# Cross-attention values three steps behind the scores, with three buffers of weights, and a reordered batch end

## The edit

- The values of step k - 3, not k - 2, stand around the scores of step k. `pr` has three buffers in place of two; for its room a pad is made smaller, and so is the scratch for dynamic DMA.
- A batch's last three value steps come as six parts in the order (57,0), (58,1), (57,1), (58,0), (59,1), (59,0), which changes halves twice. Before, the last two came as four parts, with two drains and with two projections of the next batch in the middle; those projections now follow. One semaphore that counts parts replaces the two for halves and steps.
- In the last batch the first tile of the output projection and the splitting of the linear layer's weights stand behind the last values; before, they stood ahead of them.
- In pass 0 a step (j = 6) takes two maxima in place of one. The two copies that spread a reciprocal over partitions stand in two steps. The copies of the first queries are issued at the first key projection of chunk 1, before at its last one.

```diff
@@ -190,7 +190,7 @@
...
 HID_AT = 192
-HID_PAD = 1408
+HID_PAD = 384
 EDGE = -(-KV2 // 2 * S2 // P)
@@ -841,6 +841,16 @@
...
 UNITS2 = 4 * len(BLOCKS)
+LAG = 3
+
+
+TAIL = ((0, 0), (1, 1), (0, 1), (1, 0), (2, 1), (2, 0))
+ORDER = [(k, i) for k in range(STEPS - LAG) for i in range(2)] + [(STEPS - LAG + k, i) for k, i in TAIL]
+
+
+def parts_until(steps):
+
+    return 2 * max((n + 1 for n, (k, _) in enumerate(ORDER) if k < steps), default=0)
@@ -883,20 +893,20 @@
...
             left = [("max", p + 1, i) for i in range(UNITS2) if p + 1 < PASSES]
-        n = (2 if j < 2 else 1) if p == 0 else 0 if j == 0 else 1 + (j in twice)
+        n = 1 + (j < 2 or j == 6) if p == 0 else 0 if j == 0 else 1 + (j in twice)
         units, left = left[:n], left[n:]
-        before, behind = [[("pv", k - 2, i)] * (k >= 2) for i in range(2)]
+        before, behind = [[("pv", k - LAG, i)] * (k >= LAG) for i in range(2)]
         scores = [("scores", k)]
-        s += scores + before + units + behind if j == 2 else before + scores + behind + units
+        s += scores + before + units + behind if j == LAG else before + scores + behind + units
         if p in (1, 2) and j < 2:
...
             s += [("sums", 2 * (p - 1) + j // 7)]
-        if p and j in (5, 8):
-            s += [("spread", 2 * (p - 1) + j // 8)]
+        if p and j in (5, 6, 8, 9):
+            s += [("spread", 2 * (p - 1) + j // 8, (j + j // 8) % 2 ^ 1)]
         if p == 3 and j in (2, 3):
@@ -912,16 +922,16 @@
...
-    tail = [("pv", k, i) for k in (STEPS - 2, STEPS - 1) for i in range(2)]
-    ends = [(what, n) for n in (OUTS - 2, OUTS - 1) for what in ("sums", "spread")]
+    tail = [("pv", k, i) for k, i in ORDER[-len(TAIL):]]
+    ends = [(*what[:1], n, *what[1:]) for n in (OUTS - 2, OUTS - 1) for what in (("sums",), ("spread", 0), ("spread", 1))]
     s = [(x, 0) for x in projection_steps(False)]
...
         if b + 1 == B:
-            return s + [(x, b) for x in body + [("first_rows",)] + tail + ends if x[-1] != "next"]
+            return s + [(x, b) for x in body + tail + [("weights",), ("first_rows",)] + ends if x[-1] != "next"]
         s += [(x[:-1], b + 1) if x[-1] == "next" else (x, b) for x in body]
         head = projection_steps(True)
-        s += [(x, b) for x in tail[:2]] + [(x, b + 1) for x in head[:2]] + [(x, b) for x in tail[2:]]
+        s += [(x, b) for x in tail] + [(x, b + 1) for x in head[:2]]
         for i, x in enumerate(ends):
@@ -963,7 +973,7 @@
...
         pr_mem = nc.sbuf_base
-        pr = sb("b_pr", [P, 2, 2, 2 * BANK], F32R)
+        pr = sb("b_pr", [P, LAG, 2, 2 * BANK], F32R)
         mx = sb("b_mx", [P, 2, 2, 4, len(BLOCKS)])
@@ -1018,10 +1028,10 @@
...
         s_made, exp_done = sem("b_s_made", STEPS), sem("b_exp_done", STEPS, 1)
-        p_hi, pv_half, pv_done = sem("b_p_hi", STEPS), sem("b_pv_half", 2 * STEPS), sem("b_pv_done", STEPS)
+        p_hi, pv_part = sem("b_p_hi", STEPS), sem("b_pv_part", 4 * STEPS)
         p_lo = sem("b_p_lo", STEPS, 2)
         o_out = [sem(f"b_o_out{s}", PASSES) for s in range(2)]
-        columns, recips, recs_made, spread = (sem(f"b_{k}", OUTS) for k in ("columns", "recips", "recs_made", "spread"))
+        columns, recips, recs_made, spread = (sem(f"b_{k}", OUTS * n) for k, n in (("columns", 1), ("recips", 1), ("recs_made", 1), ("spread", 2)))
         y_made = sem("b_y_made", OUTS, 2)
@@ -1090,15 +1100,15 @@
...
             act.wait_ge(exp_done.sem, exp_done.at(b, k + 1))
-            if k >= 2:
-                act.wait_ge(pv_done.sem, pv_done.at(b, k - 1))
-            act.activation(pr[0:rows, k % 2, HI, :], pf[0:rows, k % 2, :], ACT.Copy).then_inc(p_hi.sem, 1)
+            if k >= LAG:
+                act.wait_ge(pv_part.sem, pv_part.at(b, parts_until(k - LAG + 1)))
+            act.activation(pr[0:rows, k % LAG, HI, :], pf[0:rows, k % 2, :], ACT.Copy).then_inc(p_hi.sem, 1)
...
             e.wait_ge(p_hi.sem, p_hi.at(b, k + 1))
-            e.tensor_tensor(pr[0:rows, k % 2, LO, at], pf[0:rows, k % 2, at], f(pr[0:rows, k % 2, HI, at]),
+            e.tensor_tensor(pr[0:rows, k % LAG, LO, at], pf[0:rows, k % 2, at], f(pr[0:rows, k % LAG, HI, at]),
                             ALU.subtract).then_inc(done.sem, 1)
@@ -1137,7 +1147,7 @@
...
                 if b:
-                    sp.wait_ge(pv_done.sem, pv_done.at(b, 0))
+                    sp.wait_ge(pv_part.sem, pv_part.at(b, parts_until(0)))
                 sp.wait_ge(q_hi.sem, q_hi.at(b, 2))
@@ -1187,9 +1197,9 @@
...
                     what, j, i = proj[arg[0]]
+                    if (what, j, i) == ("k", 1, 0):
+                        first_queries(b)
                     if (what, i) == ("k", KTILES - 1) and (j % 2 or j == NCH - 1):
-                        if j == 1:
-                            first_queries(b)
                         sp.wait_ge(kv_hi.sem, kv_hi.at(b, arg[0] + 1))
@@ -1202,7 +1212,7 @@
...
                     sp.dma_start(lw[:], lora_w).then_inc(lw_in, 16)
-                elif kind == "spread":
+                elif kind == "spread" and arg[1] == 1:
                     n = arg[0]
@@ -1324,7 +1334,9 @@
...
                 p, t = divmod(k, NT2)
-                if part == 0:
+                n = ORDER.index((k, part))
+                first, crossed = (k, 1 - part) not in ORDER[:n], n and sum(ORDER[n]) % 2 != sum(ORDER[n - 1]) % 2
+                if first:
                     pe.wait_ge(p_hi.sem, p_hi.at(b, k + 1))
@@ -1334,19 +1346,17 @@
...
                             pe.wait_ge(s.sem, s.at(b, p))
-                else:
-
-                    pe.wait_ge(pv_half.sem, pv_half.at(b, 2 * (k + 1)))
+                if crossed:
+
+                    pe.wait_ge(pv_part.sem, pv_part.at(b, 2 * n))
                 for i, (a, m) in enumerate(PARTS):
...
                         mm = pe.matmul(sum_of(s), v[side(r), slot(2 * (p // 2) + s), a, t, :],
-                                       pr[side(r), k % 2, m, s * BANK:(s + 1) * BANK],
-                                       start=t == 0 and part == 0 and i == 0, stop=t == NT2 - 1 and part == 1 and i == 2)
-                        if part == 0 and i == 2:
-                            mm.then_inc(pv_half.sem, 1)
-                if part == 1:
-                    mm.then_inc(pv_done.sem, 1)
+                                       pr[side(r), k % LAG, m, s * BANK:(s + 1) * BANK],
+                                       start=t == 0 and first and i == 0, stop=t == NT2 - 1 and not first and i == 2)
+                        if i == 2:
+                            mm.then_inc(pv_part.sem, 1)
@@ -1475,19 +1485,19 @@
...
                     high_part(act, b, arg[0])
-                    if b == END:
-                        for c in range(C):
-                            act.wait_ge(w_sum, c + 1)
-                            act.activation(ws[:, HI, c, :], wt[:, c, :], ACT.Copy).then_inc(w_hi, 1)
+                elif kind == "weights":
+                    for c in range(C):
+                        act.wait_ge(w_sum, c + 1)
+                        act.activation(ws[:, HI, c, :], wt[:, c, :], ACT.Copy).then_inc(w_hi, 1)
                 elif kind == "wo2":
...
                     act.wait_ge(late_in.sem, 16 * len(last_loads))
-                    act.wait_ge(pv_done.sem, pv_done.at(b, 2 * NT2))
+                    act.wait_ge(pv_part.sem, pv_part.at(b, parts_until(2 * NT2)))
                     act.activation(wo_s[:, k, HI, :], woraw[:, k, :], ACT.Copy).then_inc(wo_hi, 1)
...
                     n = 2 * (k // NT2)
-                    act.wait_ge(pv_done.sem, pv_done.at(b, k + 1))
+                    act.wait_ge(pv_part.sem, pv_part.at(b, parts_until(k + 1)))
                     act.wait_ge(y_made.sem, y_made.at(b, n - 1))
@@ -1495,11 +1505,9 @@
...
-                    n = arg[0]
+                    n, i = arg
                     act.wait_ge(recs_made.sem, recs_made.at(b, n + 1))
-                    for i in range(32, HD2, 32):
-                        s = act.activation(recs[i:i + 32, :], recs[0:32, :], ACT.Copy)
-                    s.then_inc(spread.sem, 1)
+                    act.activation(recs[32 * (i + 1):32 * (i + 2), :], recs[0:32, :], ACT.Copy).then_inc(spread.sem, 1)
@@ -1584,14 +1592,14 @@
...
                     low_part(dve, b, arg[0] - (kind == "scores"), slice(0, 2 * BANK), p_lo)
-                    if kind == "split" and b == END:
-                        for c in range(C):
-                            dve.wait_ge(w_full, c + 1)
-                            dve.tensor_tensor(wt[:, c, :], ps_w[c % 2], wt[:, c, :], ALU.add).then_inc(w_sum, 1)
+                elif kind == "weights":
+                    for c in range(C):
+                        dve.wait_ge(w_full, c + 1)
+                        dve.tensor_tensor(wt[:, c, :], ps_w[c % 2], wt[:, c, :], ALU.add).then_inc(w_sum, 1)
                 elif kind == "pv" and arg[0] % NT2 == NT2 - 1 and arg[1] == 1:
...
                     n = 2 * (k // NT2) + 1
```

(10 more changed lines are left out.)

## What the kernel has to compute

```python
# per batch: 1601 context rows + 256 latents = 1857 keys, 16 query heads of 96, 4 key heads
hidden = jnp.concatenate([context, latents], axis=1)
q = (latents @ Wq.T).reshape(b, q_len, H, HD)
k = (hidden @ Wk.T).reshape(b, s_len, KV, HD)
v = (hidden @ Wv.T).reshape(b, s_len, KV, HD)
...
scores = jnp.einsum('bkgqd,bksd->bkgqs', q, k) * scale
attn = jax.nn.softmax(scores.astype(jnp.float32), axis=-1).astype(q.dtype)
out = jnp.einsum('bkgqs,bksd->bkgqd', attn, v)
...
return out @ Wo.T
```

## The kernel as it stood

| | |
|---|---|
| median of 3 runs | 1940.89 us (1939.85 to 1945.45) |
| profiled execution | 1940.37 us, span 1938.6 us, granted clock 0.993 |
| TensorE busy | 1825.4 us, 94% of the span, 12264 matmuls |
| VectorE busy | 1239.1 us, 64% |
| ScalarE busy | 1155.5 us, 60% |
| GpSimd busy | 733.8 us, 38% |
| DMA | 103.36 MB, mean 53 GB/s |

### Profiler output for the unedited kernel

How to read it: one execution, slowest core, us unless ns; L and a number is a source line. 1 busy time by engine, 2 the same in 40 slices (tenths; PEclk the granted TensorE clock), 3 DMA queues, 4 the chain that set the end, 5 groups by cost and what they waited for, 6 DMA issues and landing times.

```text
span 1938.6 us, 33969 instructions
## 1 busy us (share of the span) xinstructions
PE 1825.4 (94%) x12264; PEld 1521.8 (79%) x12264; DVE 1239.1 (64%) x2225; ACT 1155.5 (60%) x2000; POOL 733.8 (38%) x760
## 2 busy tenths in 40 slices
PE   7999999999999999999999999899999899998998
PEld 5888888888888788777779777688777697776676
DVE  5766666666667504777746777546777557776455
ACT  6766666666666624467664566753676744667521
POOL 5766767757776604012203022221122130123531
PEclk8999999999999999999999999999999999999999
DMA  4101100101002244201104000123011035000220
GB/s 170 28 28 28 54 26 28 37 18 54 27 27 88 105 183 125 62 12 31 31 9 130 16 20 28 32 62 86 1 31 31 20 85 180 12 15 9 85 84 33
DMA packets 69842, 103.36 MB, mean 53 GB/s; under 512 B 10324, under 2 KB 48596, under 8 KB 68952
## 3 DMA queue, kind: packets, MB, share of 16 engines
q1 hardware_dynamic: 69720, 101.69, 17.2%
HBM read 69.58 MB, written 20.99 MB: 47 GB/s over the span
## 4 chain that ended last, share of the span: by engine, by line
PE 40%; DVE 12%; ACT 4%; issue 4%; SPq 1%; DMA 1%; POOL 1%; ACTq 0%; DVEq 0%; POOLq 0%
PE b_o_ps L1343 12%; PE b_s L1321 10%; DVE b_pr L1101 5%; DVE b_mx L1571 5%; PE b_m L1368 3%; PE b_s L1257 3%; PE b_o_ps L1261 3%; PE b_m L1288 2%; PE b_s L1261 2%; PE b_o_ps L1257 2%; ACT b_pr L1095 2%; PE b_m L1280 1%; ACT b_pf L1475 1%; PE b_o_ps L1392 1%; DVE b_recs L1603 1%
## 5 line engine op out<-in xcount | busy, mean ns | idle before, releaser
L1343 PE MATMUL b_o_ps<-b_pr,b_v 64*97 64x512 f32 x2880 | 422.3, 397 | 57.4 <-DVE b_pr L1101 55.7
L1101 DVE TENSOR_TENSOR b_pr<-b_pf,b_pr 128x1024 fp32r<-128x1024 f32 (+1 forms) x240 | 307.8, 1283 | 171.3 <-ACT b_pr L1095 171.3
L1343 PEld LDWEIGHTS b_o_ps<-b_pr,b_v 64*97 64x97 f32 x2880 | 251.5, 160 | 152.3 <-issue 94.9
L1475 ACT ACTIVATE b_pf<-b_s 128x1024 f32<-128x1024 f32 (+1 forms) x240 | 246.0, 1025 | 206.9 <-PE b_s L1321 198.2
L1321 PE MATMUL b_s<-b_q,b_kx 64*128 64x512 f32 (+2 forms) x2400 | 325.5, 393 | 6.2 <-issue 2.6
L1571 DVE TENSOR_REDUCE b_mx<-b_m 128x2 f32<-128x1024 f32 (+1 forms) x256 | 282.1, 1120 | 69.7 <-PE b_m L1288 67.3
L1321 PEld LDWEIGHTS b_s<-b_q,b_kx 64*128 64x128 f32 (+2 forms) x2400 | 240.3, 181 | 54.3 <-ACT b_pf L1475 15.1
L453 PE MATMUL a_ring<-a_xt,w_a 128*128 128x512 f32 x1128 | 277.5, 397 | 0.0
L1095 ACT ACTIVATE b_pr<-b_pf 128x1024 fp32r<-128x1024 f32 (+1 forms) x240 | 254.3, 1059 | 20.5 <-PE b_o_ps L1343 14.4
L453 PEld LDWEIGHTS a_ring<-a_xt,w_a 128*128 128x128 f32 x1128 | 207.9, 190 | 40.8
L509 PE MATMUL a_ring<-a_wo,a_y 128*128 128x512 f32 x768 | 192.8, 400 | 1.3 <-DVE a_y L732 1.3
(11 more groups left out here) (157 smaller groups left out, 2951.8 us busy)
## 6 DMA issues: line engine op xcount, KB each, us to landing
hraw<-in_ctx_t SPq DMA_DIRECT2D x92, 128.0 KB, 2.3
raw_a<-in_w_qkv SPq DMA_DIRECT2D x30, 384.0 KB, 3.2
raw_a<-in_w_o SPq DMA_DIRECT2D x32, 256.0 KB, 2.9
queries<-a_q SPq DMA_DIRECT2D x24, 256.0 KB, 2.0
attended<-b_y SPq DMA_DIRECT2D x32, 192.0 KB, 2.1
y_first<-attended SPq DMA_DIRECT2D x4, 1536.0 KB, 7.0
x_t<-a_xt SPq DMA_DIRECT2D x2, 2048.0 KB, 8.4
b_qraw<-queries SPq DMA_DIRECT2D x32, 128.0 KB, 2.8
```

Of the source, the lines that this page charges most:

```text
L1101: e.tensor_tensor(pr[0:rows, k % 2, LO, at], pf[0:rows, k % 2, at], f(pr[0:rows, k % 2, HI, at]), ALU.subtract).then_inc(done.sem, 1)
L1343: mm = pe.matmul(sum_of(s), v[side(r), slot(2 * (p // 2) + s), a, t, :], pr[side(r), k % 2, m, s * BANK:(s + 1) * BANK], start=t == 0 and ...
L1475: act.activation(pf[0:rows, k % 2, :], ps_s[0:rows, :], ACT.Exp, scale=SCALE_B).then_inc(exp_done.sem, 1)
```

## Measured

Change in run time: -4.5%.

| | before | after |
|---|---|---|
| median | 1941.93 us (1939.85 to 1945.45, 4 runs) | 1854.82 us (1853.58 to 1856.05, 4 runs) |
| span and clock of the profiled execution | 1938.6 us, 0.993 | 1854.3 us, 0.995 |

The ratio is 0.955, with a 95% interval of 0.9533 to 0.9566: faster by 4.5%, or 87.1 us. The forecast was 1888 us, in a range of 1878 to 1904 us. The sign was right, and the size was 53 us of 87.

A forecast was written before the change was run, and what follows sets the result against it. The prediction took TensorE to bound the kernel where the change acts, so its idle time counts. Gains of 47 + 3 + 3 = 53 us off 1940.9 us gave 1888 us, range 1878 to 1904 us.

The forecast's parts named there:

- The sign: Whole kernel: faster with a chance of 0.94, the same 0.03, slower 0.03.
- 47 of the 55.7 us go: Value matmuls waiting for VectorE's low weights: 47 of 55.7 us of TensorE's idle time vanish, some returning at pass starts and drains.
- at least 3.1 us of new slack: Between making and using low weights: one more step adds at least 3.1 us, above the longest wait of 2.0 us.
- two smaller gains, 3 and 3 us: Earlier query copies save some 3 of 7.9 us waited for first keys; later output(0) about 3 of 4.3 before first turn.
- TensorE bounded the stage: One batch's attention: TensorE busy 207.66 of 225 us, VectorE 153.04, ScalarE 147.68, so TensorE's idle time counts.
- VectorE was late, not too slow: Low-weight waits are lateness, not rate: VectorE's 2.4 us of work per step stays under TensorE's.
- The drains: At a batch's end: the number of the two drains does not fall, so some wait returns there.
- The granted clock didn't fall: Granted clock already 0.99: a fuller TensorE loses nothing there that the forecast could read.
- Some wait did return at the starts of all passes: Pass starts: some low-weight wait returns, since the sums' copies must still be made first.
- The way to a slower kernel: Later values delay copies and projections, holding VectorE's maxima: 55.7 us reappear plus 28 us at pass ends, about 1969 us; slower 0.03.

## Afterwards

### Why the prediction had the right cause and too small a size

**The main cause.** The change is 87.1 us faster (ratio 0.955) above all because the value matmuls no longer wait for the low weights that VectorE makes. With the three-step lag alone the kernel took 57.5 us less; with only the wait put back into the changed kernel (values of a step wait for the low weights of the next) 83.1 us of the gain were gone, and the time was that of before within 0.2%. A third buffer without the longer lag changed nothing (ratio 1.0003). VectorE's instruction itself took 1.28 us in both.

**The step "47 of the 55.7 us go" failed, as a term too small by itself.** The forecast took the idle time that the profile puts down to the low weights as all that could be won, and cut it by a sixth. Two errors lie in it. First, a wait costs more than its idle time: a half-array matmul of 512 columns lasts 0.39 us in the records, and in a stream the next pair starts after 0.21 us, so about 0.17 us of each wait hide in the busy time of the matmul before it. From start to start, the value matmuls lost 77.3 us (counting gaps over 0.3 us) and the profile showed 57.4 us as idle; without a threshold, their starts took 81.2 us less after the change. TensorE's busy time fell by 23.1 us for the same 12264 matmuls, and with the wait put back it rose by 24.0 us. Some 5 of the 23.1 us and 3 of the 24.0 are another cost of long waits that the forecast left out: the granted clock, which fell to half for 3.4 us behind waits of 1.8, 2.0 and 4.3 us in the kernel before. Second, nothing was left of these waits but the drains (4.1 us by starts), not a sixth: their mean was 0.7 us and their longest 2.0 us, and the forecast's own comparison, at least 3.1 us of new slack (2.6 us from scores to scores in the last pass, as it turned out), said that none should survive.

**The step "two smaller gains, 3 and 3 us" failed by more, as the whole of what the rest gives.** The two gains that it named came in their size: idle time before the first keys' matmuls went from 7.9 to 5.0 us (now for low keys), and before the first turn (the first transposes behind the output projection) from 4.3 to 1.1 us. But on top of the lag the rest of the change was worth 29 us: 11.0 us for the places inside the passes and 19.1 us for the batch ends, each measured by undoing it in the changed kernel. The forecast had no term for the wait of 1.2 us for the negated maxima in pass 0 of each batch (4.9 us, gone when one maximum is made a step earlier). Nor had it one for the two spread copies of ScalarE: once the values don't wait, they delay the next exponential in eight steps by 0.66 us (5.3 us), and split over two steps they don't. At the batch ends, too, the rest mends more than the named gains. With the lag alone the first keys cost 10.0 us, more than before. With the batch ends undone the first keys and the first turn cost 5.7 and 3.3 us more idle time than after the change, the four extra drains of a plain order 1.6 us, and the granted clock, lower behind these waits, an estimated 3 to 5 us.

**These terms hang together.** Without the lag the rest was worth 17.4 us, with it 29 us. A part of it is no gain on the kernel before but mends what the lag brings up: by starts, scores behind values lost 2.4 us before, 12.5 us with the lag alone and 6.9 us with both.

**What held.** TensorE bounded the stage, and VectorE was late, not too slow: 137 us busy in a batch's scores both before (of 194 us) and after (of 175). The drains (waits between parts that swap halves) kept their number (12) and cost (4.1 us by starts). The granted clock didn't fall (0.993 and 0.995) with TensorE 97% busy. Some wait did return at the starts of all passes but a batch's first, 0.3 us by starts before the scores in most of them. The way to a slower kernel, that VectorE would hold its maxima, came only at a small size: waits of coarse scores for them inside the passes are 2.4 us, where there were none.

### What to carry to other kernels

Measure a wait from start to start of the waiting engine's instructions and subtract the pitch of an undisturbed stream: where instructions overlap, the shown idle time is a lower bound, here 57 of at least 77 us. Look at the granted clock just behind the longest waits too. If an engine is late in a fixed order but has time to spare, compare the new slack with the longest wait; if the slack is larger, expect all of it to go. Then look for what is hidden under the waits that go: the next limit in each step (here ScalarE's chain from one exponential to the next, 3.3 us against a step of 2.6 us) eats part of the gain unless the same change mends it.

### What was not expected of the hardware

A wait hides in the busy time, for the length of a matmul's overlapped end (0.17 us here): for the same 12264 matmuls the busy time was 1802.3 us without the waits and 1826.3 us with them. A wait that is no longer shows no idle time at all. Three of the kernel before were such: their starts came 0.38 us after the last, in place of 0.21 us, with no idle time. They are few; of the 127 late value starts 23 more had no idle time, but 12 of these only follow a drain, 6 ran at the half clock, and 5 stand where values follow other work.

Single waits of 1.8 to 4.3 us were followed, in part of the cases, by 3.4 us at the half clock, in which a pair of value matmuls started every 0.42 us in place of 0.232. The batches repeat each other closely: from the first to the last start of their scores the first three took 193.9 us each before, and 174.6, 174.6 and 174.5 us after.
